# Output projection of eight linear-attention blocks in token order, its norm read without a forward transpose, and the feed-forward before them run inside their first steps

## The chip, the cores and the metric

The kernel runs on one core of one Trainium2 chip. The metric is the time of one execution in microseconds on the device. TensorE multiplies matrices, VectorE, ScalarE and GpSimd (POOL in the rows) work element by element, SyncE (SP) starts transfers. Each engine works through its own instructions in the order of its program; semaphores tie the engines together.

## The reference, cut to what matters

The input has 8 x 512 tokens of 128 values, in float32. An attention over the 16 heads of each token with a norm comes first, then a gated feed-forward (hidden 384) with a norm, then eight blocks, then a mixture of 64 experts with a norm. The change is in the feed-forward and the blocks:

```python
# feed-forward
h = silu(x @ wg.T) * (x @ wu.T)
x = layernorm(x + h @ wd.T)                     # eps 1e-5
x0 = x                                          # added again after the blocks
# blocks
for i in range(8):
    residual = x
    Q = elu(x @ Wq[i] + bq[i]) + 1
    K = elu(x @ Wk[i] + bk[i]) + 1
    value = x @ Wv[i] + bv[i]
    KV = sum_over_tokens(K * value)             # per sequence of 512 and channel
    Ksum = sum_over_tokens(K)
    V = Q * KV / (Q * Ksum + 1e-6)
    attn_out = gelu(V @ Wo[i] + bo[i])
    x = ln(attn_out + residual) * ln1_s[i] + ln1_b[i]
    residual = x
    h = gelu(x @ W1[i] + b1[i])                 # 512 hidden
    x = ln(gelu(h @ W2[i] + b2[i]) + residual) * ln2_s[i] + ln2_b[i]
```

## The kernel before, in words

The activations lie in SBUF as `xt`, channels on the 128 partitions and 4096 tokens along the free dimension, in 8 chunks of 512 tokens, one per sequence. Stage A (attention), stage B (`stage_b`, feed-forward) and stage CD (`stage_cd`: blocks, routing, experts, sum) follow one another, with a barrier of all engines between them.

Stage B is a loop of 8 + 4 steps over chunks: gate and up products into two banks each (L497, L500), silu on ScalarE (L526), their product on VectorE (L546), the down product (L510), the residual (L554), and a norm. A norm is made of helpers: `norm_fwd` (L426) turns a chunk to tokens on partitions with four TensorE transposes; `norm_stats` on VectorE takes statistics (L433, L438); `norm_rstd` on GpSimd adds eps and takes the power −1/2 (L444, L446); `norm_apply` on VectorE subtracts and scales out of PSUM (L453, four instructions); `norm_back` (L462) transposes back. GpSimd then copies the result to `xt0`.

The blocks are a loop of 69 steps over 64 items (block, chunk). Step s works on several items at once, each at another lag: item s does q, k, v (L784 to L788) and elu; item s − 1 (`A_WO`) the output projection; s − 2 (`A_N1`) the first norm; s − 3 (`A_W1`) the hidden product (L754); s − 4 (`A_W2`) W2 (L829); s − 5 (`A_N2`) the second norm. The order within a step, written out by hand on each engine:

- TensorE: forward transposes of the first norm; q, k, v; W2; forward transposes of the second norm; back transposes of the first; half of the hidden products; output projection (L859); the other half; back transposes of the second norm.
- ScalarE: table load for exp and ln (L973); exp of q and of k (L978, L981); ln and exp for 1/(Q Ksum + eps) (L986, L989); table load for gelu (L991); gelu of W2 (L1011); two hidden gelus (L957); gelu of the output projection with its bias (L1032); two hidden gelus; eviction of the finished x (L1039).
- VectorE: statistics of the first norm; `wo_kv` = Wo scaled by KV (L1139); the two eq operations (L1146, L1148); apply of the first norm; clamp of ek (L1167); qf (L1172); statistics of the second norm; kf (L1197); x1 (L1204); apply of the second norm; kv (L1220).
- GpSimd: rstd of the first norm; qz (L1379); residual addition after W2 (L1396); rstd of the second norm; residual addition after the output projection (L1404).

The output projection is computed with channels on partitions, `wo_kv` standing and 512 tokens moving:

```python
pe.matmul(b_g[:], wo_kv[:, c % 2, :], qz[:, c % 2, :], start=True, stop=True).then_inc(wo_done, 1)
...
act.activation(g1[:], b_g[:], ACT.Gelu_apprx_tanh, bias=k.wo[:, g % 2, D:D + 1]).then_inc(g1_done, 1)
...
pool.tensor_tensor(L1.y[:, c % 2, :], g1[:], k.xt[:, at(c)], ALU.add).then_inc(L1.y_ready, 1)
```

SyncE loads the weights of block g (`load_block`, six transfers) after `x_ready` says that block g − 2 is done, and clears a part of a DRAM buffer behind each.

Of the kernel before, what the change touches and what calls it, by code (L numbers as in the profile page):

```python
# [13 lines left out]
P = 128  # L14
# [22 lines left out]
O_LN1 = D + 1  # L37
# [38 lines left out]
class Shared:  # L76


    def __init__(self, nc, ctx):
# [16 lines left out]
        self.wqkv, self.wo = sb("wqkv", [P, 2, W1COLS]), sb("wo", [P, 2, D + 1])  # L96
# [304 lines left out]
class Norm:  # L401


    def __init__(self, nc, ctx, sem, name, fwd_bank, back_bank, eps, xn=None, ring=2, y=None):
        sb = lambda n, s: ctx.enter_context(nc.sbuf_tensor(f"{name}_{n}", s, F32))
        self.fwd, self.back, self.eps, self.ring = fwd_bank, back_bank, eps, ring
        self.mark, self.y = sb("mark", [P, 1]), sb("y", [P, 2, CH]) if y is None else y
        self.st, self.mv = sb("st", [P, TPC, 6]), sb("mv", [P, TPC, 2])
        self.var, self.rstd = sb("var", [P, TPC]), sb("rstd", [P, 2, TPC])
        self.xn = sb("xn", [P, 2, TPC, D]) if xn is None else xn  # L410
        self.y_ready, self.fwd_done, self.stat_done, self.aggr_done, self.var_done, self.rstd_done, \
            self.xn_done, self.back_done = (sem(f"{name[2:]}_{n}") for n in (
                "y_ready", "fwd_done", "stat_done", "aggr_done", "var_done", "rstd_done", "xn_done", "back_done"))
# [7 lines left out]

def norm_fwd(pe, k, L, n, c):
    pe.wait_ge(L.y_ready, n + 1)
    wait_older(pe, L.xn_done, n, 1)
    for j in range(TPC):
        mm = pe.transpose(L.fwd[:, j * D:(j + 1) * D], L.y[:, c % 2, j * D:(j + 1) * D], k.ident[:])  # L426
    mm.then_inc(L.fwd_done, 1)


def norm_stats(dve, k, L, n, c):  # L430
    dve.wait_ge(L.fwd_done, n + 1)
    for j in range(TPC):
        st = dve.bn_stats(L.st[:, j, :], L.fwd[:, j * D:(j + 1) * D])  # L433
    st.then_inc(L.stat_done, 1)
    dve.wait_ge(L.stat_done, n + 1)
# [3 lines left out]
    ag.then_inc(L.aggr_done, 1)  # L439


def norm_rstd(pool, k, L, n, c):
    pool.wait_ge(L.aggr_done, n + 1)
    pool.tensor_tensor(L.var[:], L.mv[:, :, 1], L.eps[:], ALU.add).then_inc(L.var_done, 1)  # L444
    pool.wait_ge(L.var_done, n + 1)
# [3 lines left out]
def norm_apply(dve, k, L, n, c):  # L449
    dve.wait_ge(L.rstd_done, n + 1)  # L450
# [15 lines left out]
def stage_b(nc, k, a):  # L466


    with ExitStack() as ctx:
        sb = lambda n, s, t=F32: ctx.enter_context(nc.sbuf_tensor("b_" + n, s, t))  # L470
        sem = cleared_later(nc, ctx, "b_")
        w = sb("w", [P, 3 * HIDDEN])
        sg, h = sb("sg", [P, 2, CH]), sb("h", [P, 2, NJ, CH])
# [1020 lines left out]
```

## Time and profile before

| what | value |
|---|---|
| median of 3 runs | 1286.6 us (1285.41 to 1287.77) |
| profiled execution, its own time | 1287.02 us |
| its span, first to last instruction | 1284.0 us |
| busy in the span | TensorE 93%, VectorE 77%, ScalarE 65%, GpSimd 54% |
| mean granted clock of TensorE | 0.955 |

The profile is of one execution. Times in it are microseconds from the span's start, durations of one instruction are partly nanoseconds. A line of a timeline merges successive instructions of one kind; its length runs to the modelled end of the last, so the pitch of two lines is told by their starts. Idle time in brackets stands before the instruction, with what ended it.

### The profile page before, as it was taken

The page shows a single profiled execution, that of the slowest core. Times are in us where ns is not written, and L with a number is a line of the kernel's source. Part 1 is how long each engine was busy: PE and PEld are TensorE (multiplying, and loading weights), DVE is VectorE, ACT ScalarE, POOL GpSimd, SP SyncE. Part 2 cuts the span into 40 slices and gives each one's busy share as a digit, 9 for nine tenths or more (in the row PEclk, how much of TensorE's full clock was granted, in tenths as well). Part 3 has the DMA queues.
Part 4 walks back from the last instruction along what each step waited for, and adds up shares of the span by engine and source line. Part 5 has one row for each costly group of instructions (what it writes and reads, how often), then busy time and mean ns, then how long its engine had stood idle before and what let it go on. Part 6 is the DMA issues. An engine that isn't in the chain of part 4 may idle for free. (4 is left out here: it accounts for less than half of the span.)

```text
span 1284.0 us, 19315 instructions
## 1 busy us (share of the span) xinstructions
PE 1189.2 (93%) x5225; PEld 721.5 (56%) x5225; DVE 992.8 (77%) x3345; ACT 829.9 (65%) x1342; POOL 693.0 (54%) x848
## 2 busy tenths in 40 slices
PE   6999979958999999999999999999999997669967
PEld 5888854423545545545555455554554554548867
DVE  6999955546888888888888888888888877866446
ACT  2444432247788887887878878888788775535335
POOL 4887840224555545455555454554545576657775
PEclk9999989969999999999999999999999999679669
DMA  2000000040000200200200200200200020326553
GB/s 92 2 1 2 2 26 1 0 156 1 1 1 3 89 1 1 91 0 1 91 1 1 91 1 1 91 1 1 96 1 1 1 72 12 59 72 200 165 179 94
DMA packets 41881, 54.52 MB, mean 42 GB/s; under 512 B 13573, under 2 KB 31463, under 8 KB 41776
## 3 DMA queue, kind: packets, MB, share of 16 engines
q1 hardware_dynamic: 34608, 41.49, 10.3%
q0 software_dynamic: 7168, 11.81, 3.2%
q8 instruction: 44, 0.72, 0.2%
q14 instruction: 61, 0.50, 0.1%
HBM read 39.37 MB, written 24.66 MB: 50 GB/s over the span
## 5 line engine op out<-in xcount | busy, mean ns | idle before, releaser
L754 PE MATMUL bank<-xt,wf 128*128 128x512 f32 x512 | 241.0, 593 | 1.5 <-ACT c_second L957 1.5
L957 ACT ACTIVATE c_second<-bank,wf 128x512 f32<-128x512 f32 x256 | 175.5, 687 | 96.0 <-PE bank L754 82.6
L829 PE MATMUL bank<-c_second,wf 128*128 128x512 f32 x512 | 230.2, 592 | 0.0
L453 DVE TENSOR_SCALAR c_third<-bank,c_ln_mv,c_ln_rstd 128x128 f32<-128x128 f32 x512 | 174.6, 403 | 18.4 <-POOL c_ln_rstd L446 15.3
L433 DVE BATCH_NORM_STATS2 c_ln_st<-bank 128x6 f32<-128x128 f32 x512 | 113.9, 285 | 74.6 <-PE bank L426 74.6
L829 PEld LDWEIGHTS bank<-c_second,wf 128*128 128x128 f32 x512 | 97.0, 190 | 120.5 <-issue 120.5
L754 PEld LDWEIGHTS bank<-xt,wf 128*128 128x128 f32 x512 | 92.1, 190 | 94.0 <-issue 93.2
L446 POOL TENSOR_TENSOR c_ln_rstd<-c_ln_var,mhalf 128x4 f32<-128x4 f32 x128 | 132.3, 1033 | 10.0
L1379 POOL TENSOR_TENSOR c_first<-c_first 128x512 f32<-128x512 f32 x64 | 81.0, 1265 | 101.6 <-ACT c_first L989 101.6
L1396 POOL TENSOR_TENSOR c_third<-c_third,xt 128x512 f32<-128x512 f32 x64 | 81.9, 1280 | 75.5 <-ACT c_third L1011 75.5
L1404 POOL TENSOR_TENSOR c_third<-c_third,xt 128x512 f32<-128x512 f32 x64 | 81.5, 1273 | 64.5 <-ACT c_third L1032 64.5
L444 POOL TENSOR_TENSOR c_ln_var<-c_ln_mv,eps 128x4 f32<-128x4 f32 x128 | 27.3, 213 | 140.0 <-DVE c_ln_mv L438 140.0
L426 PEld LDWEIGHTS bank<-ident,c_third 128*128 128x128 f32 x512 | 59.2, 142 | 58.6 <-issue 45.4
L1167 DVE TENSOR_SCALAR c_first<-c_first 128x512 f32<-128x512 f32 x64 | 87.1, 1361 | 0.8 <-ACT c_first L981 0.8
L426 PE MATMUL bank<-ident,c_third 128*128 128x128 f32 x512 | 79.7, 279 | 8.3 <-POOL c_third L1404 5.1
L973 ACT ACT_TABLE_LOAD x65 | 83.4, 1283 | 2.6 <-PEq L157 1.5
L462 PEld LDWEIGHTS bank<-ident,c_third 128*128 128x128 f32 x512 | 62.0, 141 | 39.4 <-issue 35.5
L991 ACT ACT_TABLE_LOAD x65 | 83.4, 1283 | 1.1
L462 PE MATMUL bank<-ident,c_third 128*128 128x128 f32 x512 | 77.9, 275 | 5.5 <-DVE c_third L453 5.5
L784 PE MATMUL bank<-xt,wqkv 128*128 128x512 f32 x128 | 68.0, 613 | 3.3 <-PEq L157 2.3
L859 PE MATMUL bank<-c_first,c_wo_kv 128*128 128x512 f32 x128 | 66.5, 601 | 4.4 <-POOL c_first L1379 4.4
L216 PE MATMUL bank<-ident,a_prod 128*128 128x128 f32 x512 | 63.7, 279 | 6.8 <-issue 4.0
(223 smaller groups left out, 2523.9 us busy)
## 6 DMA issues: line engine op xcount, KB each, us to landing
contrib<-zeros SPq DMA_DIRECT2D x32, 512.0 KB, 5.0
c_first<-in_wgu SPq DMA_DIRECT2D x32, 192.0 KB
c_first<-in_wd SPq DMA_DIRECT2D x32, 96.0 KB
wf<-in_w SPq DMA_DIRECT2D x8, 258.0 KB, 2.9
wf<-in_w SPq DMA_DIRECT2D x8, 256.5 KB, 3.0
xt<-in_xt SPq DMA_DIRECT2D x8, 256.0 KB, 5.1
rows<-base SPq DMA_DIRECT2D x8, 256.0 KB, 4.9
out<-c_third SPq DMA_DIRECT2D x32, 64.0 KB, 1.8
```

The source lines that it names most:

```text
L426: mm = pe.transpose(L.fwd[:, j * D:(j + 1) * D], L.y[:, c % 2, j * D:(j + 1) * D], k.ident[:])
L433: st = dve.bn_stats(L.st[:, j, :], L.fwd[:, j * D:(j + 1) * D])
L446: pool.tensor_tensor(L.rstd[:, c % 2, :], L.var[:], k.mhalf[:], ALU.pow).then_inc(L.rstd_done, 1)
L453: ts = dve.tensor_scalar(L.xn[:, c % L.ring, j, :], L.fwd[:, j * D:(j + 1) * D], L.mv[:, j, 0:1], L.rstd[:, c % 2, j:j + 1], ALU.subtract, ...
L462: mm = pe.transpose(L.back[:, j * D:(j + 1) * D], L.xn[:, c % L.ring, j, :], k.ident[:])
L754: pe.matmul(b_h[j % 2][:], k.wf1[:, g % 2, j * P:(j + 1) * P], k.xt[:, at(c)], start=True, stop=True).then_inc(hp_done, 1)
L829: mm = pe.matmul(b_g[:], k.wf2[:, g % 2, j * D:(j + 1) * D], h[:, c % 2, j, :], start=j == 0, stop=j == NF - 1)
L957: act.activation(h[:, c % 2, j, :], b_h[j % 2][:], ACT.Gelu_apprx_tanh, bias=k.wf1[:, g % 2, FF + j:FF + j + 1]).then_inc(hg_done, 1)
L973: act.preload_act_table_set(EXP_LN_SET)
L991: act.preload_act_table_set(GELU_SET)
L1167: dve.tensor_scalar(ek[:], ek[:], 1.0, None, ALU.min).then_inc(ekmin_done, 1)
L1396: pool.tensor_tensor(L2.y[:, c % 2, :], g2[:], k.xt[:, at(c)], ALU.add).then_inc(L2.y_ready, 1)
```

## The change

- The output projection is turned: for each of four token tiles `qz` stands and `wo_kv` moves (`out_product`), so tokens are on partitions. Its bias, now along the free dimension, is added by VectorE out of PSUM (`out_bias`, behind the second norm's apply and ahead of kv); ScalarE's gelu works in place on the sum (`out_gelu`).
- The first norm reads that sum from SBUF (`token_major`); its four forward transposes are gone.
- The residual that it needs is kept in token order: the second norm (in the feed-forward, its norm) writes into `kept`, the space of `k.base`, and GpSimd multiplies by ln2's scale (one step later, `A_RES` = 6) and adds ln2's bias (two steps later), both from `by_column`, a broadcast copy of bo, ln2_s, ln2_b that `load_block` brings as a seventh transfer. The load of block g waits for those additions too.
- Stage B is no stage of its own: chunk c of it runs in the steps from c − 4 of the blocks' loop, which now begins at −4. It has one bank for gate and one for up. In steps with feed-forward work the orders differ, and steps 0 to 3 have a third table load for silu.
- Semaphores are merged (several steps of one chain count on one), with the waits on other counts.

```diff
 def norm_stats(dve, k, L, n, c):
-    dve.wait_ge(L.fwd_done, n + 1)
+    dve.wait_ge(L.y_ready if L.token_major else L.fwd_done, n + 1)
     for j in range(TPC):
-        st = dve.bn_stats(L.st[:, j, :], L.fwd[:, j * D:(j + 1) * D])
+        st = dve.bn_stats(L.st[:, j, :], L.tile(c, j))
...
+    def tile(self, c, j):
+        cols = slice(j * D, (j + 1) * D)
+        return self.y[:, c % 2, cols] if self.token_major else self.bank[:, cols]
...
-        ts = dve.tensor_scalar(L.xn[:, c % L.ring, j, :], L.fwd[:, j * D:(j + 1) * D], L.mv[:, j, 0:1],
+        ts = dve.tensor_scalar(L.xn[:, c % L.ring, j, :], L.tile(c, j), L.mv[:, j, 0:1],
                                L.rstd[:, c % 2, j:j + 1], ALU.subtract, ALU.mult)
...
-                        (k.wf1, a["w2"], slice(O_F1, O_F2)), (k.wf2, a["w2"], slice(O_F2, O_LN2)), (k.ln2, a["w2"], slice(O_LN2, W2COLS))):
+                        (k.wf1, a["w2"], slice(O_F1, O_F2)), (k.wf2, a["w2"], slice(O_F2, O_LN2)), (k.ln2, a["w2"], slice(O_LN2, W2COLS)),
+                        (k.by_column, a["wr"], slice(0, 3 * D))):
...
-        L1 = Norm(nc, ctx, sem, "c_ln1", b_fwd, b_back, k.eps6, xn=quad(part(third, 2, 2)), y=pair(part(third, 0, 2)))
-        L2 = Norm(nc, ctx, sem, "c_ln2", b_fwd, b_back, k.eps6, xn=quad(part(third, 6, 2)), y=pair(part(third, 4, 2)))
+        kept = k.base[:].rearrange("p (c j) d -> p c j d", j=TPC)
+        column = lambda g, i: k.by_column[:, g % 2, i * D:(i + 1) * D].unsqueeze(1).to_broadcast([P, TPC, D])
+        L1 = Norm(nc, ctx, sem, "c_ln1", None, b_back, k.eps6, quad(part(third, 2, 2)), 2, pair(part(third, 0, 2)), token_major=True)
+        L2 = Norm(nc, ctx, sem, "c_ln2", b_fwd, b_back, k.eps6, kept, NC, pair(part(third, 4, 2)))
...
+        A_WO, A_N1, A_W1, A_W2, A_N2, A_RES = 1, 2, 3, 4, 5, 6
+        HEAD = 4
+        chunk = lambda s, lag: s + HEAD - lag if 0 <= s + HEAD - lag < NC else None
...
                 if g >= 2:
-                    sp.wait_ge(x_ready, NC * g)
+                    sp.wait_ge(x_ready, NC * (g - 1))
+                    sp.wait_ge(res_done, 2 * NC * (g - 1))
                 load_block(sp, k, a, g)
...
+            def out_product(s):
+                if i := item(s, A_WO):
+                    n, g, c = i
+                    pe.wait_ge(wokv_done, n + 1)
+                    pe.wait_ge(qz_done, n + 1)
+                    done(pe, g2_done, s, A_W2 if chunk(s, 0) is None else A_W2 + 1)
...
+                    for j in range(TPC):
+                        mm = pe.matmul(b_g[:, j * D:(j + 1) * D], qz[:, c % 2, j * TILE:(j + 1) * TILE], wo_kv[:, c % 2, :], start=True, stop=True)
+                    mm.then_inc(wo_done, 1)
...
-                if i := item(s, A_N1):
-                    n, g, c = i
-                    done(pe, L2.xn_done, s, A_N2 + 1)
-                    norm_fwd(pe, k, L1, n, c)
...
+                if (c := chunk(s, 3)) is not None:
...
+                    norm_back(pe, k, B, c, c)
+                if (c := chunk(s, 2)) is not None:
...
+                    norm_fwd(pe, k, B, c, c)
+                if (c := chunk(s, 0)) is not None:
+                    gate_up(c, 0)
+                if (c := chunk(s, 1)) is not None:
...
+                    for j in range(NJ):
...
+                        mm = pe.matmul(b_g[:], fw[:, 2 * HIDDEN + j * P:2 * HIDDEN + (j + 1) * P], fh[:, c % 2, j, :], start=j == 0, stop=j == NJ - 1)
...
+                if (c := chunk(s, 0)) is not None:
+                    gate_up(c, 1)
+                    out_product(s)
+                    gate_up(c, 2)
...
                 w1_half(s, 0)
+                if chunk(s, 0) is None:
+                    out_product(s)
                 w1_half(s, 2)
...
+            def out_gelu(s):
+                if i := item(s, A_WO):
+                    n, g, c = i
+                    act.wait_ge(zb_done, n + 1)
+                    act.activation(g1[:], g1[:], ACT.Gelu_apprx_tanh).then_inc(g1_done, 1)
...
                 gelu_half(s, 0)
-                if i := item(s, A_WO):
...
-                    act.activation(g1[:], b_g[:], ACT.Gelu_apprx_tanh, bias=k.wo[:, g % 2, D:D + 1]).then_inc(g1_done, 1)
+                if chunk(s, 0) is None:
+                    out_gelu(s)
                 gelu_half(s, 2)
...
+            def out_bias(s):
+                if i := item(s, A_WO):
+                    n, g, c = i
+                    dve.wait_ge(wo_done, n + 1)
+                    done(dve, L1.y_ready, s, A_WO + 1)
+                    dve.tensor_tensor(chunks(g1), chunks(b_g[:]), column(g, 0), ALU.add).then_inc(zb_done, 1)
...
                     norm_apply(dve, k, L2, n, c)
+                if chunk(s, 0) is None:
+                    out_bias(s)
                 if i := item(s, 0):
...
+                if (i := item(s, A_RES + 1)) and i[1] < BLOCKS - 1:
+                    n, g, c = i
+                    pool.wait_ge(res_done, 2 * n + 1)
+                    pool.tensor_tensor(kept[:, c, :, :], kept[:, c, :, :], column(g, 2), ALU.add).then_inc(res_done, 1)
...
-                    pool.tensor_tensor(L1.y[:, c % 2, :], g1[:], k.xt[:, at(c)], ALU.add).then_inc(L1.y_ready, 1)
+                    pool.tensor_tensor(chunks(L1.y[:, c % 2, :]), chunks(g1), kept[:, c, :, :], ALU.add).then_inc(L1.y_ready, 1)
+                if (i := item(s, A_RES)) and i[1] < BLOCKS - 1:
+                    n, g, c = i
...
+                    pool.wait_ge(L2.back_done, n + 1)
+                    pool.tensor_tensor(kept[:, c, :, :], kept[:, c, :, :], column(g, 1), ALU.mult).then_inc(res_done, 1)
```

On GpSimd the addition of ln2's bias stands behind the first norm's rstd, and the multiplication at the step's end, behind the residual addition that was L1404. On the other engines what the diff does not show keeps its place.

## Rows read from the trace of the kernel before

**Rows 1.** Windows, 400 us of the blocks: window, length, busy PE, PEld, DVE, ACT, POOL, clock.
```profile
400.00:800.00 400.00, 399.07 (x1304) 201.84 (x1303) 336.93 (x1178) 325.15 (x426) 202.09 (x228) 1.00 0.08 30
```

**Rows 2.** Timeline of TensorE, one step: start, length (us), engine, line, operation, count.
```profile
611.84 1.02 PE L784 MATMUL bank<-xt,wqkv 128*128 128x512 f32 x2
...
620.45 1.02 PE L859 MATMUL bank<-c_first,c_wo_kv 128*128 128x512 f32 x2
...
623.02 0.60 PE L462 MATMUL bank<-ident,c_third 128*128 128x128 f32 x4
623.65 0.63 PE L426 MATMUL bank<-ident,c_third 128*128 128x128 f32 x4
624.11 1.02 PE L784 MATMUL bank<-xt,wqkv 128*128 128x512 f32 x2
```

**Rows 3.** Timeline of ScalarE, same step; in brackets: idle before it, releaser.
```profile
611.54 0.77 ACT L1039 ACTIVATE xt<-bank,ln 128x512 f32<-128x512 f32 x1
612.33 1.28 ACT L973 ACT_TABLE_LOAD   x1
613.63 0.69 ACT L978 ACTIVATE c_first<-bank,wqkv 128x512 f32<-128x512 f32 x1
614.21 0.68 ACT L981 ACTIVATE c_first<-bank,wqkv 128x512 f32<-128x512 f32 x1
...
615.62 0.63 ACT L989 ACTIVATE c_first<-c_first 128x512 f32<-128x512 f32 x1
616.27 1.28 ACT L991 ACT_TABLE_LOAD   x1
618.06 0.69 ACT L1011 ACTIVATE c_third<-bank,wf 128x512 f32<-128x512 f32 x1 [0.50 <-PE bank L829]
...
621.51 0.69 ACT L1032 ACTIVATE c_third<-bank,wo 128x512 f32<-128x512 f32 x1 [0.17 <-PE bank L859]
```

**Rows 4.** Timeline of GpSimd in the same step.
```profile
616.33 1.26 POOL L1379 TENSOR_TENSOR c_first<-c_first 128x512 f32<-128x512 f32 x1 [1.52 <-ACT c_first L989]
618.82 1.26 POOL L1396 TENSOR_TENSOR c_third<-c_third,xt 128x512 f32<-128x512 f32 x1 [1.23 <-ACT c_third L1011]
620.04 0.20 POOL L444 TENSOR_TENSOR c_ln_var<-c_ln_mv,eps 128x4 f32<-128x4 f32 x1
```

**Rows 5.** Timeline of VectorE in the same step.
```profile
614.35 0.43 DVE L1146 TENSOR_SCALAR c_first<-c_first 128x512 f32<-128x512 f32 x1 [0.77 <-ACT c_first L978]
...
616.43 1.45 DVE L1167 TENSOR_SCALAR c_first<-c_first 128x512 f32<-128x512 f32 x1
...
619.49 0.37 DVE L438 BATCH_NORM_AGGREGATE c_ln_mv<-c_ln_st 128x2 f32<-128x6 f32 x4
...
621.37 1.37 DVE L453 TENSOR_SCALAR c_third<-bank,c_ln_mv,c_ln_rstd 128x128 f32<-128x128 f32 x4 [0.15 <-POOL c_ln_rstd L446]
622.66 0.74 DVE L1220 SCALAR_TENSOR_TENSOR c_first<-bank,wqkv,c_first 128x512 f32<-128x512 f32 x1
```

**Rows 6.** Timeline of VectorE in step 1 of the blocks.
```profile
275.77 0.42 DVE L1167 TENSOR_SCALAR c_first<-c_first 128x512 f32<-128x512 f32 x1
```

**Rows 7.** Groups by line, VectorE, whole run: busy us, mean ns | idle before.
```profile
L546 DVE TENSOR_TENSOR b_h<-b_sg,bank 128x512 f32<-128x512 f32 x24 | 16.5, 688 | 23.2 <-PE bank L500 21.3 <-issue 1.0 <-ACT b_sg L526 0.9
L1139 DVE TENSOR_SCALAR c_wo_kv<-wo,c_kvsum 128x128 f32<-128x128 f32 x64 | 16.3, 255 | 0.1
```

**Rows 8.** Timeline of TensorE among the experts.
```profile
1158.16 1.06 PE L891 MATMUL bank<-wsd,c_third 96*128 96x128 f32 x8
```

**Rows 9.** Timeline of TensorE from stage B to the blocks' step 6.
```profile
185.82 2.08 PE L497 MATMUL bank<-xt,b_w 128*128 128x512 f32 x2 [2.11 <-DVE b_w L535]
...
217.18 1.02 PE L497 MATMUL bank<-xt,b_w 128*128 128x512 f32 x2
...
278.45 2.04 PE L859 MATMUL bank<-c_first,c_wo_kv 128*128 128x512 f32 x2 [2.73 <-POOL c_first L1379]
...
329.01 1.02 PE L784 MATMUL bank<-xt,wqkv 128*128 128x512 f32 x2
```

More of the change, by code:

```diff
@@ L655, in stage_cd @@
         mask = side[:].bitcast(BF16)[:, :, :, 2 * E:3 * E]
+        fw = side[:].rearrange("p c j w -> p (c j w)")[:, 0:3 * HIDDEN]
+        fh = fourth[:].rearrange("p (r j w) -> p r j w", r=2, j=NJ)
+        fs = pair(part(sixth, 0, 2))
+        B = Norm(nc, ctx, sem, "c_ffn", b_fwd, b_back, k.eps5, kept, NC, pair(part(fifth, 0, 2)))
+        (fw_done, proj_done, fsilu_done, fh_done, down_done, ffn_ready, copied) = map(
+            sem, "fw_done proj_done fsilu_done fh_done down_done ffn_ready copied".split())
         got_mask = got.bitcast(BF16)[:, :, 2 * (D + E):2 * (D + E) + E]
@@ L751, in w1_half @@
                     for j in (first, first + 1):
+                        if n == 0 and j == 0:
+                            pe.wait_ge(fh_done, NC * NJ)
                         if n >= 1 or j >= 2:
@@ L989, in _ @@
                     act.activation(z[:], lz[:], ACT.Exp, scale=-1.0).then_inc(z_done, 1)
-                if s <= N:
+                if (c := chunk(s, 0)) is not None:
+                    if (c_ := chunk(s, 3)) is not None:
+                        ffn_evict(c_)
+                    if c == 0 or s >= 0:
+                        act.preload_act_table_set(SILU_SET)
+                    for j in range(NJ):
+                        m = NJ * c + j
+                        act.wait_ge(proj_done, 2 * m + 1)
+                        if m >= 2:
+                            act.wait_ge(fh_done, m - 1)
+                        act.activation(fs[:, m % 2, :], b_h[0][:], ACT.Silu).then_inc(fsilu_done, 1)
+                elif (c := chunk(s, 3)) is not None:
+                    ffn_evict(c)
+                if 0 <= s <= N:
                     act.preload_act_table_set(GELU_SET)
+                if chunk(s, 0) is not None:
+                    out_gelu(s)
                 if (c := of(r, 2, NC)) is not None:
@@ L1129, in _ @@
                     d_constants()
-                if i := item(s, A_N1):
+                mixed = chunk(s, 1) is not None
+                if (i := item(s, A_N1)) and not mixed:
                     n, g, c = i
@@ L1160, in _ @@
                     i.then_inc(mv_done, 1)
-                if i := item(s, A_N1):
+                if (i := item(s, A_N1)) and not mixed:
                     n, g, c = i
@@ L1379, in _ @@
                     pool.tensor_tensor(qz[:, c % 2, :], qf[:, c % 2, :], z[:], ALU.mult).then_inc(qz_done, 1)
+                if (c := chunk(s, 2)) is not None:
+                    norm_rstd(pool, k, B, c, c)
+                if (i := item(s, A_N1)) and mixed:
+                    n, g, c = i
+                    norm_rstd(pool, k, L1, n, c)
                 if (c := of(r, 2, NC)) is not None:
-                    pool.wait_ge(top_done, c + 1)
+                    pool.wait_ge(top_done, 2 * c + 1)
                     pool.tensor_tensor(side[:, c, :, 0:E], lg[:, c % 4, :, :], m8[:, c % 4, :, 0:1].to_broadcast([P, TPC, E]), ALU.subtract)\
```

373 lines of the change are left out of this document (177 added, 196 removed).

## The prediction

> **What bounds the kernel now.** I read the windows first, to find the stage that holds the time, then the timeline of one step on each engine, and last the starts of the stages. In the blocks TensorE is busy 399.07 of 400 us [rows 1], and one step follows the next after 624.11 − 611.84 = 12.27 us [rows 2]. The reader is to see that the four transposes of the first norm (L426) are the last thing before the next step's first product: the back transposes start at 623.02, L426 only at 623.65, and the q product at 624.11 [rows 2]. VectorE is busy 336.93 us in the same 400, 10.3 us a step [rows 1]. ScalarE runs one unbroken file from the eviction at 611.54 to the end of the second table load, then waits for W2's product until 618.06, and its gelu of the output projection, L1032 at 621.51, follows L859, which started at 620.45 [rows 2, 3]. So today ScalarE waits only for TensorE, and every wait of one step ends at TensorE's file.
>
> **The change, TensorE.** Removed: the four forward transposes of the first norm and the wait in front of them. Without them q could follow the back transposes, which take about 0.44 us as L426 does from 623.65 to 624.11 in 0.46 [rows 2]: 623.02 + 0.44 = 623.46 instead of 624.11, 0.65 us less, so a step of 11.62 us if TensorE stayed the bound. The output product becomes four products of 128 columns. The nearest row, eight instructions of 128 columns, takes 1.06 us [rows 8] where L859's two of 512 take 1.02 [rows 2]: no change.
>
> **The change, the loop that closes.** The bias leaves ScalarE's gelu, because it now lies along the free dimension, and becomes a VectorE addition (`out_bias`) that stands behind the second norm's apply. `out_gelu` waits for it, and ScalarE's two last gelus, the eviction and all of the next step stand behind `out_gelu`. Going round from one `out_gelu`, at t = 0, each price from a row of before:
>
> - three gelus to the eviction: 3 × 0.58, the pitch from 613.63 to 614.21 [rows 3] = 1.74;
> - from the eviction's start to the GELU load's start 616.27 − 611.54 = 4.73, and a load's pitch 613.63 − 612.33 = 1.30 [rows 3]: the gelu of W2 starts at 7.77. The EXP eq comes at 3.83, and z ends at 1.74 + 615.62 + 0.63 − 611.54 = 6.45;
> - from that gelu to the addition L1396 on GpSimd 618.82 − 618.06 = 0.76 [rows 3, 4]: 8.53;
> - the second norm's rstd stands behind that addition on GpSimd, 620.04 − 618.82 = 1.22 [rows 4], and the apply behind the rstd, 621.37 − 620.04 = 1.33 [rows 4, 5]: 11.08;
> - the four applies until the next VectorE instruction, 622.66 − 621.37 = 1.29 [rows 5]: 12.37;
> - the bias addition, PSUM and SBUF to SBUF, 512 columns: no such line exists before. The nearest row is L546, 0.69 [rows 7]; bounds are an SBUF-only operation of 512 columns, 0.43, and L1220, 0.74 [rows 5]. I take 0.69, and 0.05 for the hand-over: 13.11.
>
> So a step cannot be shorter than 13.1 us, 0.84 longer than today, although TensorE has less to do. Each link is an order in a queue or a wait, so nothing hides it; the unknown addition moves it by −0.26 or +0.05.
>
> **The change, the port.** The residual is now kept in token order, and GpSimd gets two more operations of 128x512 a step, the addition of ln2's bias (behind the first norm's rstd) and the multiplication (last). At L1396's 1.26 [rows 4] they fit GpSimd's time. But while GpSimd's L1379 runs from 616.33 [rows 4], VectorE's clamp of ek (L1167, SBUF to SBUF) takes 1.45 us [rows 5] where the same line took 0.42 with GpSimd idle [rows 6]: it stands until the other ends. L1220, with one operand in PSUM, takes 0.74 while GpSimd's next addition runs [rows 5]. So SBUF-only scalar operations on VectorE and GpSimd's additions exclude each other, and the first norm's applies, which read PSUM today, now read SBUF and join them. The Trainium skill, "SBUF — State Buffer", section "Who interferes with whom", says the same of one-input VectorE operations in a two-port mode: whichever engine starts first holds the shared pair for its whole instruction. The trace agrees (1.45 against 0.42), and by that rule the bias addition, with one operand in SBUF, stays free.
>
> In the new step the eq clamp is ready at 3.83 + 0.69 + 0.05 = 4.57. The two eq operations (0.43 each [rows 5]), the four applies (about 0.25 each, L1139 [rows 7]) and the ek clamp (0.42) make 2.3 us; GpSimd's ln2 addition, ready at about 4.8, and qz, ready at 6.5, make 2.52. All in one file end at 9.4.
> - If VectorE keeps its turn: GpSimd has 4.57 + 2.3 + 2.52 = 9.4 behind it before L1396, which was due at 8.53: +0.9, a step of 14.0.
> - If GpSimd gets each release: the ek clamp ends at 9.4, the second norm's statistics 1.98 later (from 616.43 + 1.45 to 619.49 + 0.37 [rows 5]) at 11.4, rstd 1.33, applies 1.29, bias 0.74: 14.8. If L1396 also gets in ahead of the clamp, 16.0.
> - Without any collision, 13.1.
>
> I take 14.2, nearer the first, because the eq clamp is ready 0.25 us before GpSimd's addition. By the Trainium skill's rule above alone the clamp, first to start, would hold the port and the step would be 14.0, the time 1361; the rows leave open who gets a release, so their bounds stand.
>
> **The change, the feed-forward.** The diff also runs the old stage B in four head steps and the first block steps. Before, from the first product of stage B at 185.82 to step 6 of the blocks at 329.01 [rows 9] were 143.2 us, fill and drain included. Now the head's four steps cost what they cost before, 217.18 − 185.82 = 31.4 [rows 9], plus 1 because gate and up have one bank each: step 0 at 218. A mixed step has VectorE's 10.3 plus three hidden products, the residual and the bias, 5 × 0.69: 13.8 at most; the first two lack a norm. I take six steps of 14.1, hand-overs and the third table load of 1.3 us included, so step 6 at 303, 26 us earlier. Bounds: 11.6 each (TensorE alone), 41 us earlier; 13.8 + 3.45 each, 8 us.
>
> **At nothing:** merged semaphores (the same waits on other counts); the seventh weight load and its later issue, in step 8g − 2, covered by more than a step before block g needs it (some 12 us late if that cover went, seven times: 84 us); the copy to xt0, moved; GpSimd's own time; the drain, which has no residual operations.
>
> **Sum.** 58 steps from 6 to 63: 58 × (14.2 − 12.27) = +112, minus 26: the span goes from 1284.0 to 1370; the profiled execution took 1287.02, 3.0 more than its span (the median of the runs is 1286.6): 1373 us.
>
> **Rivals.**
> 1. The loop closes but the port costs nothing (13.1): 58 × 0.84 = 49, minus 26: 1310. For it: the operations are short and may interleave; against it: L1167's 1.45.
> 2. GpSimd gets each release, 14.8 to 16.0: 1287 − 26 + 147 to 216, 1408 to 1477. For it: VectorE's eq operations wait for one another, which leaves releases.
> 3. TensorE's clock. After an idle time of 2.73 us the pair L859 took 2.04 us [rows 9] instead of 1.02 [rows 2]: 1.2 in place of 2.4 GHz. With 11.6 of 14.2 us busy, gaps of up to 1.4 us are left. If that were enough, q, k, v (2.6 us at full clock) would double and bring W2's gelu 1 us later: a step of 15.2, 1287 − 26 + 170 = 1431. Against it: the gaps are half as long.
> 4. The other side: `out_gelu` does not hold ScalarE up and TensorE stays the bound, 11.62 a step: 58 × 0.65 = 38 and 26 less, 1223. The place is the wait of `out_gelu`; it decides if the loop comes to less than 12.27, so 0.84 shorter than the rows make it. Only a bias that hardly takes time would bring that near.
>
> **How the numbers follow.** My forecast (a step of 13.5 to 14.6: 1332 to 1396) has 0.45; rival 1 0.17; rival 2 0.26; rival 3 0.05; rival 4 0.06; no change, a loop near 12.7, 0.01. That leaves slower 0.93, same 0.01, faster 0.06, at the 0.2% that a measurement of this kernel can tell from nothing. The range, 1306 to 1442, holds rival 1 almost whole, the forecast, the lower half of rival 2 and rival 3.
>
> **What would show it.** In the profile after: the blocks' step between 13.5 and 14.6 us; TensorE below 90% busy there; `out_gelu` idle some 3 us before it, released by VectorE's bias; the bias right behind the second norm's applies; the ek clamp or the eq operations, or GpSimd's ln2 addition, stretched by a microsecond; step 0 near 218 us and step 6 near 303. I am wrong if `out_gelu` still follows TensorE, or if TensorE is 99% busy with a step under 12 us.

## The result, and the profile after

The kernel before took 1286.76 us (1285.41 to 1287.77, four runs on the same chip), the changed one 1382.57 us (1379.97 to 1383.82, four runs): a ratio of 1.0743, 95% interval 1.0724 to 1.0762. The profiled span went from 1284.0 to 1378.3 us. The forecast was 1373.

The windows of the kernel after, 400 us of the blocks (columns as in [rows 1]):

```profile
450.00:850.00 400.00, 342.63 (x1202) 176.73 (x1202) 330.11 (x1060) 276.84 (x372) 252.63 (x258) 1.00 0.07 24
```

TensorE was busy 399 of 400 us [rows 1]; now it is busy 343, at a granted clock of 1.00 still. No engine is full. A stretch like that is set by a loop of waits, and the timeline shows which. One step of the kernel after, all engines (idle before and its releaser in brackets):

```profile
656.15 1.02 PE L729 MATMUL bank<-xt,wqkv 128*128 128x512 f32 x2
656.17 0.63 ACT L938 ACTIVATE c_third<-c_third 128x512 f32<-128x512 f32 x1 [2.46 <-DVE c_third L1128]
...
657.85 0.78 ACT L1029 ACTIVATE xt<-bank,ln 128x512 f32<-128x512 f32 x1
...
660.66 0.43 DVE L1154 TENSOR_SCALAR c_first<-c_first 128x512 f32<-128x512 f32 x1 [0.96 <-ACT c_first L958]
660.87 1.34 POOL L1401 TENSOR_TENSOR base<-base,c_third 128x512 f32<-128x512 f32 x1
...
661.12 1.38 DVE L1156 TENSOR_SCALAR c_first<-c_first 128x512 f32<-128x512 f32 x1
...
662.43 2.08 DVE L456 TENSOR_SCALAR c_third<-c_third,c_ln_mv,c_ln_rstd 128x128 f32<-128x128 f32 x4
...
662.64 1.26 POOL L1417 TENSOR_TENSOR c_first<-c_first 128x512 f32<-128x512 f32 x1 [0.43 <-ACT c_first L969]
...
663.88 0.69 ACT L1006 ACTIVATE c_third<-bank,wf 128x512 f32<-128x512 f32 x1
664.42 0.41 DVE L1175 TENSOR_SCALAR c_first<-c_first 128x512 f32<-128x512 f32 x1
664.65 1.32 POOL L1439 TENSOR_TENSOR c_third<-c_third,xt 128x512 f32<-128x512 f32 x1 [0.74 <-ACT c_third L1006]
...
666.40 0.37 DVE L441 BATCH_NORM_AGGREGATE c_ln_mv<-c_ln_st 128x2 f32<-128x6 f32 x4
...
666.85 0.20 POOL L447 TENSOR_TENSOR c_ln_var<-c_ln_mv,eps 128x4 f32<-128x4 f32 x1 [0.89 <-DVE c_ln_mv L441]
...
668.18 1.37 DVE L456 TENSOR_SCALAR base<-bank,c_ln_mv,c_ln_rstd 128x128 f32<-128x128 f32 x4
669.47 0.68 DVE L1128 TENSOR_TENSOR c_third<-bank,c_third 128x512 f32<-128x512 f32 x1
...
670.16 1.02 PE L729 MATMUL bank<-xt,wqkv 128*128 128x512 f32 x2
670.18 0.63 ACT L938 ACTIVATE c_third<-c_third 128x512 f32<-128x512 f32 x1 [2.46 <-DVE c_third L1128]
```

The step is 670.16 − 656.15 = 14.01 us (12.27 before [rows 2]). Read it from one `out_gelu` (L938, 656.17) to the next (670.18). ScalarE waits 2.46 us ahead of it for VectorE's bias (L1128), where L1032 waited 0.17 for TensorE [rows 3]. The bias follows the second norm's applies (L456 out of PSUM, into `base`), these follow the rstd (L447), and here is the link that the eye must not miss: L447 waits 0.89 us for VectorE's statistics (L441), although GpSimd's addition L1439 had ended. The statistics are late because VectorE was held up twice at 661 to 664 us: the second eq operation, L1156, took 1.38 us beside GpSimd's L1401 (the addition of ln2's bias), and the four applies of the first norm took 2.08 beside L1417 (qz). From the first eq operation at 660.66 to the statistics VectorE works without a break, so all of this delay reaches L441.

Where the span went, from the starts of TensorE's stages in the kernel after (those of before are [rows 9]):

```profile
184.07 2.08 PE L670 MATMUL bank<-xt,c_side 128*128 128x512 f32 x2 [2.19 <-DVE c_side L1131]
...
216.92 1.02 PE L729 MATMUL bank<-xt,wqkv 128*128 128x512 f32 x2
...
314.32 1.02 PE L729 MATMUL bank<-xt,wqkv 128*128 128x512 f32 x2
...
341.60 1.02 PE L729 MATMUL bank<-xt,wqkv 128*128 128x512 f32 x2
361.50 1.02 PE L729 MATMUL bank<-xt,wqkv 128*128 128x512 f32 x2
...
1118.63 1.02 PE L729 MATMUL bank<-xt,wqkv 128*128 128x512 f32 x2
```

Step 6 begins at 314.32 instead of 329.01: 14.7 us won. From step 6 to step 63, the last, are 804.3 us; before, from 329.01 to 1029.06, they were 700.0: 104.3 lost. From there to the end are 259.7 us instead of 254.9: 4.7 lost. Together −14.7 + 104.3 + 4.7 = +94.3, the difference of the spans.

### The profile page after: what moved, and what is told of

Its sections match the earlier page's. It is cut to its first block and busy times, and to the rows that moved or that the text cites. A ratio compares the mean times of both kernels' runs of the same rounds, so it can differ in the third digit from the quotient of the medians.

```text
span 1378.3 us, 19691 instructions
## 1 busy us (share of the span) xinstructions
PE 1172.1 (85%) x5353; PEld 719.0 (52%) x5353; DVE 1064.4 (77%) x3409; ACT 817.1 (59%) x1346; POOL 839.7 (61%) x960
## 5 line engine op out<-in xcount | busy, mean ns | idle before, releaser
L686 PE MATMUL bank<-xt,wf 128*128 128x512 f32 x512 | 244.9, 601 | 1.6 <-ACT c_second L927 1.5
L800 PE MATMUL bank<-c_second,wf 128*128 128x512 f32 x512 | 233.2, 599 | 3.5 <-DVE c_fifth L1191 3.5
L1451 POOL TENSOR_TENSOR c_third<-c_third,base 128x512 f32<-128x512 f32 x64 | 81.1, 1268 | 179.2 <-ACT c_third L938 179.2
L800 PEld LDWEIGHTS bank<-c_second,wf 128*128 128x128 f32 x512 | 97.8, 192 | 125.2 <-issue 124.8
L465 PE MATMUL bank<-ident,c_third 128*128 128x128 f32 x256 | 40.6, 282 | 116.8 <-DVE c_third L456 116.8
L456 DVE TENSOR_SCALAR c_third<-c_third,c_ln_mv,c_ln_rstd 128x128 f32<-128x128 f32 x256 | 130.0, 567 | 3.1 <-POOL c_ln_rstd L449 3.0
L938 ACT ACTIVATE c_third<-c_third 128x512 f32<-128x512 f32 x64 | 40.3, 630 | 147.7 <-DVE c_third L1128 147.7
L686 PEld LDWEIGHTS bank<-xt,wf 128*128 128x128 f32 x512 | 88.7, 193 | 66.9 <-issue 65.6
L436 DVE BATCH_NORM_STATS2 c_ln_st<-c_third 128x6 f32<-128x128 f32 x256 | 55.7, 281 | 83.2 <-POOL c_third L1451 83.2
L1439 POOL TENSOR_TENSOR c_third<-c_third,xt 128x512 f32<-128x512 f32 x64 | 84.7, 1323 | 48.1 <-ACT c_third L1006 48.1
L1417 POOL TENSOR_TENSOR c_first<-c_first 128x512 f32<-128x512 f32 x64 | 81.3, 1270 | 50.3 <-ACT c_first L969 50.3
L456 DVE TENSOR_SCALAR base<-bank,c_ln_mv,c_ln_rstd 128x128 f32<-128x128 f32 x256 | 87.5, 405 | 14.1 <-POOL c_ln_rstd L449 11.5
L465 PEld LDWEIGHTS bank<-ident,c_third 128*128 128x128 f32 x256 | 27.3, 142 | 131.3 <-issue 131.3
L697 PEld LDWEIGHTS bank<-c_wo_kv,c_first 128*128 128x128 f32 x512 | 68.0, 194 | 32.1 <-issue 31.9
L1156 DVE TENSOR_SCALAR c_first<-c_first 128x512 f32<-128x512 f32 x64 | 78.0, 1219 | 2.2
L447 POOL TENSOR_TENSOR c_ln_var<-c_ln_mv,eps 128x4 f32<-128x4 f32 x128 | 27.4, 214 | 84.3 <-DVE c_ln_mv L441 84.3
L1154 DVE TENSOR_SCALAR c_first<-c_first 128x512 f32<-128x512 f32 x64 | 27.3, 427 | 62.1 <-ACT c_first L958 62.1
L1401 POOL TENSOR_TENSOR base<-base,c_third 128x512 f32<-128x512 f32 x56 | 75.0, 1339 | 0.0
```

Of the source, the lines that this page charges most:

```text
L456: ts = dve.tensor_scalar(L.xn[:, c % L.ring, j, :], L.tile(c, j), L.mv[:, j, 0:1], L.rstd[:, c % 2, j:j + 1], ALU.subtract, ALU.mult)
L686: pe.matmul(b_h[j % 2][:], k.wf1[:, g % 2, j * P:(j + 1) * P], k.xt[:, at(c)], start=True, stop=True).then_inc(hp_done, 1)
L800: mm = pe.matmul(b_g[:], k.wf2[:, g % 2, j * D:(j + 1) * D], h[:, c % 2, j, :], start=j == 0, stop=j == NF - 1)
L1156: dve.tensor_scalar(eq[:], eq[:], 1.0, None, ALU.add).then_inc(eqstep_done, 1)
L1401: pool.tensor_tensor(kept[:, c, :, :], kept[:, c, :, :], column(g, 2), ALU.add).then_inc(res_done, 1)
L1417: pool.tensor_tensor(qz[:, c % 2, :], qf[:, c % 2, :], z[:], ALU.mult).then_inc(qz_done, 1)
```

## The experiments

Twelve kernels ran, all made from the changed one, each timed beside the kernel before on the same chip. Ratios are to the kernel before, with 95% intervals. Line numbers in a timeline are those of that run's own kernel.

**bias_early.** Does the place of the bias set the loop?

```diff
+                if chunk(s, 0) is None:
+                    out_bias(s)
                 if i := item(s, A_N2):
                     n, g, c = i
                     norm_apply(dve, k, L2, n, c)
-                if chunk(s, 0) is None:
-                    out_bias(s)
```

> The bias addition moved ahead of the second norm's apply on VectorE. Theory of the loop (the step is a ring that runs from the gelu of the output projection through ScalarE's file and the two norms back to the bias behind the apply): the ring loses the four applies, 1.29 us, but the ek clamp and qf before the statistics stay late by the port, so a step of 12.7 to 12.9 instead of 14.0, 57 steps x 1.2 = 68 us less than 1383: 1310 to 1318. Rival, VectorE's own file with its stalls is the bound and the place of the bias in it is the same to it: a step of 14.0, 1383.

1320.17 us (1.0263, 1.0235 to 1.0290), a step of 12.98. The rival, no change, falls: the place of one addition on VectorE is worth 62 us. Step and time lie just above what was expected, and in this order VectorE still has held-up operations (L1154 1.39 us beside L1401, the applies 2.07 beside L1417).

**residual_apart.** GpSimd's two residual operations (L1401 and L1457) go behind the second norm's rstd, where VectorE's operations have at most one operand in SBUF.

```diff
-                if (i := item(s, A_RES + 1)) and i[1] < BLOCKS - 1:
...
                 if i := item(s, A_N2):
                     n, g, c = i
                     norm_rstd(pool, k, L2, n, c)
+                if (i := item(s, A_RES + 1)) and i[1] < BLOCKS - 1:
+                    n, g, c = i
+                    pool.wait_ge(res_done, 2 * n + 1)
+                    pool.tensor_tensor(kept[:, c, :, :], kept[:, c, :, :], column(g, 2), ALU.add).then_inc(res_done, 1)
+                if (i := item(s, A_RES)) and i[1] < BLOCKS - 1:
...
                 if i := item(s, A_WO):
```

> GpSimd's two residual operations moved to the stretch between the second norm's rstd and the first norm's residual addition, where VectorE reads PSUM; nothing else. Theory: the eq operations and the applies no longer meet GpSimd's addition, the statistics of the second norm come before the addition behind W2's gelu ends, and the ring has only what it has without the port: 13.1 us a step, 57 x 0.9 = 51 us less, 1332. Rival, the port's stalls are beside the ring: no change, 1383 within 4.

1323.33 us (1.0291, 1.0265 to 1.0316), a step of 13.03; the time is 9 us below the expected 1332, in part because the step is 0.07 shorter and because steps 8 to 10, which make the routing's constants (below), take 42.6 us, 3.5 more than three steady ones, where the changed kernel pays 6.3 more. This is the loop by itself. Its timeline, with the two operations in another place (qz is L1413 here):

```profile
709.69 1.28 POOL L1448 TENSOR_TENSOR base<-base,c_third 128x512 f32<-128x512 f32 x1
709.82 0.68 DVE L1128 TENSOR_TENSOR c_third<-bank,c_third 128x512 f32<-128x512 f32 x1
...
710.53 0.63 ACT L938 ACTIVATE c_third<-c_third 128x512 f32<-128x512 f32 x1 [3.42 <-DVE c_third L1128]
...
715.48 0.43 DVE L1156 TENSOR_SCALAR c_first<-c_first 128x512 f32<-128x512 f32 x1
715.82 1.11 DVE L456 TENSOR_SCALAR c_third<-c_third,c_ln_mv,c_ln_rstd 128x128 f32<-128x128 f32 x4
...
717.00 1.39 POOL L1413 TENSOR_TENSOR c_first<-c_first 128x512 f32<-128x512 f32 x1 [1.52 <-ACT c_first L969]
...
718.24 0.69 ACT L1006 ACTIVATE c_third<-bank,wf 128x512 f32<-128x512 f32 x1
...
719.00 1.28 POOL L1435 TENSOR_TENSOR c_third<-c_third,xt 128x512 f32<-128x512 f32 x1 [0.61 <-ACT c_third L1006]
...
720.24 0.20 POOL L447 TENSOR_TENSOR c_ln_var<-c_ln_mv,eps 128x4 f32<-128x4 f32 x1
```

L1156 takes 0.43 and the four applies 1.11 where they took 1.38 and 2.08, and L447 no longer waits for the statistics but stands right behind the addition. From L938 to W2's gelu are 7.71 us, to the addition 8.47, to L447 9.71: the terms 7.77, 8.53 and 9.75 of the prediction, one after the other.

**rstd_first.** GpSimd's second rstd goes ahead of the residual addition after W2 (L1439).

```diff
+                if i := item(s, A_N2):
+                    n, g, c = i
+                    norm_rstd(pool, k, L2, n, c)
                 if i := item(s, A_W2):
...
                     pool.tensor_tensor(L2.y[:, c % 2, :], g2[:], k.xt[:, at(c)], ALU.add).then_inc(L2.y_ready, 1)
-                if i := item(s, A_N2):
-                    n, g, c = i
-                    norm_rstd(pool, k, L2, n, c)
```

> On GpSimd the second norm's rstd put ahead of the addition behind W2's gelu; nothing else. Theory: in the kernel after, that rstd waits 0.89 us for VectorE's statistics and not for the addition, so the swap gains nothing: 1383 within 4. Rival, the ring still runs through the addition (as the prediction had it): the rstd starts earlier by up to the 0.9 that the port adds, a step of 13.1 to 13.5 and 1332 to 1355.

1374.80 us (1.0689, 1.0663 to 1.0715); the steady step is 14.01, unchanged. So in the changed kernel the addition is not what the rstd waits for; it waits for VectorE, as the 0.89 of L447 said. The time, 8 us less than without the edit, is below the expected 1379 to 1387 all the same. The two profiled executions are 3.4 us apart: step 6 begins 3.2 us later than in the changed kernel, steps 6 to 10 take 3.2 less, and the stretch from the start of step 63 to the end takes 3.2 less. Why, was not followed up.

**bias_early_residual_apart.** Both edits together.

> Both: the bias ahead of the second norm's apply, and the residual's operations in the stretch behind the second norm's rstd. Theory: the ring opens (eq, applies, ek clamp unblocked, statistics done near 8.9 us after the gelu, bias near 10.9) and is shorter than TensorE's work, so TensorE is the bound again at 11.6 to 11.8 us a step: 57 x 2.3 = 131 us less than 1383, 1245 to 1260, faster than before the change. Rival, VectorE's file is the bound at 12.3 or more a step: 1285 or more.

1279.55 us over seven runs (0.9946, 0.9929 to 0.9962): faster than the kernel before, but the step is 12.27, not 11.7. A loop that the prediction did not have takes over. The same timeline of this kernel:

```profile
714.25 1.05 PE L697 MATMUL bank<-c_wo_kv,c_first 128*128 128x128 f32 x8
...
715.34 0.69 DVE L1128 TENSOR_TENSOR c_third<-bank,c_third 128x512 f32<-128x512 f32 x1 [0.31 <-PE bank L697]
715.95 1.36 DVE L456 TENSOR_SCALAR base<-bank,c_ln_mv,c_ln_rstd 128x128 f32<-128x128 f32 x4
...
717.46 0.63 PE L465 MATMUL bank<-ident,base 128*128 128x128 f32 x4 [0.43 <-DVE base L456]
```

The apply now stands behind the bias, the bias behind the output product (L697), and TensorE's own file behind the apply: L465 waits, then q, k, v, W2, a hidden half and the next product follow in order. TensorE is its own releaser, by way of VectorE. The rival, a full VectorE, is not what sets the step: VectorE waits 0.31 us ahead of the bias, and is busy 319 of 400 us of the blocks.

**rstd_first_residual_apart.** Rstd first, and the residual operations behind it.

> The second norm's rstd ahead of the addition behind W2's gelu, and the residual's operations behind that addition; the bias stays behind the apply. Theory: the swap alone moved no step, because the port's stalls kept the statistics late; with the stalls gone (13.03 a step) the ring runs through the addition again, and the swap takes part of its 1.22 us out: 12.1 to 12.3 a step, 1277 to 1290. Rival, the swap is worth nothing with or without the stalls: 13.03, 1323.

1345.93 us (1.0469, 1.0450 to 1.0488), a step of 13.55: 56 us above the expected range, and above the rival's 1323 too. GpSimd's order is now rstd, two residual operations, the addition after W2, the addition after the output projection:

```profile
707.03 1.26 POOL L1437 TENSOR_TENSOR base<-base,c_third 128x512 f32<-128x512 f32 x1
...
708.25 1.28 POOL L1443 TENSOR_TENSOR base<-base,c_third 128x512 f32<-128x512 f32 x1
...
709.49 1.26 POOL L1448 TENSOR_TENSOR c_third<-c_third,xt 128x512 f32<-128x512 f32 x1
...
710.72 1.26 POOL L1457 TENSOR_TENSOR c_third<-c_third,base 128x512 f32<-128x512 f32 x1
...
712.01 0.88 DVE L436 BATCH_NORM_STATS2 c_ln_st<-c_third 128x6 f32<-128x128 f32 x4 [2.29 <-POOL c_third L1457]
...
714.92 2.06 DVE L456 TENSOR_SCALAR c_third<-c_third,c_ln_mv,c_ln_rstd 128x128 f32<-128x128 f32 x4 [0.45 <-POOL c_ln_rstd L449]
```

The four stand in one row, VectorE waits 2.29 us for the last, the first norm comes late, and its applies run into qz again (2.06).

**bias_early_product_first.** To free the loop of L697: the output product ahead of both hidden halves on TensorE, on top of the two edits.

```diff
-                w1_half(s, 0)
                 if chunk(s, 0) is None:
                     out_product(s)
+                w1_half(s, 0)
                 w1_half(s, 2)
```

> The bias ahead of the apply and the residual's operations apart, as in the run at 12.27 a step, and on TensorE the output product ahead of both halves of the hidden products. Theory: at 12.27 the ring left is output product, bias, apply, back transposes, next step; with the product 1.7 us earlier it is covered and TensorE's own work, 11.6 us, is the bound: 11.65 to 11.8 a step, 57 x 0.55 = 31 us less than 1280, 1245 to 1253. Rival, the turned product costs TensorE more than it shows and 12.27 is its own work: 1280.

1287.26 us over ten runs (1.0009, 0.9999 to 1.0020), a step of 12.35: missed. In its timeline the product waits for W2's gelu, which holds the bank that both write (L697 at 715.63, [0.15 <-ACT c_third L1006]), and the hidden products queue behind it: ScalarE then waits 2.23 us for them. One loop was traded for another of about its length.

**constants_early.** The routing's constants (d_constants, at step 8 on VectorE, with copies on GpSimd at step 9) are made in the head steps.

```diff
-                if s == NC:
+                if s == -HEAD:
                     d_constants()
...
-                if s == NC + 1:
+                if s == -HEAD + 1:
```

> The kernel after, with the routing's constants (17 small VectorE operations in step 8, eight GpSimd copies in step 9) moved to the head, steps -4 and -3, where VectorE waits; nothing else. Theory: they were covered before the change and lie in the open ring now, since steps 8 to 10 take 48.3 us where three steady ones take 42.0: 5 to 7 us less, 1376 to 1378. Rival, the slow step 8 is the start of a new block's weights or the ring settling: 1383 within 2.

1372.89 us (1.0683, 1.0664 to 1.0703): 9.7 less than without the edit, where 5 to 7 were expected. Steps 8 to 10, 48.3 us in the changed kernel, take 42.0: 6.3 us are the constants'. The rest is not clearly the edit's in the two profiled executions, which are 7.1 us apart: steps 3 to 5 take 2.5 us less, where the runs differ in TensorE's clock (below), and step 6 1.0 less, but step 0 begins 2.8 later.

**best_constants_early.** The same on top of bias_early_product_first.

> The early bias, the residual apart, the output product first and the constants in the head. Theory: as without the constants' move, less 4 to 6 us: 1240 to 1248. Rival for the constants: no difference to the run without their move.

1279.21 us (0.9946, 0.9927 to 0.9965): 8 less than without, but 31 above the expected range, which had taken the step of 11.7 over.

**gelu_last.** If two hidden gelus stand in the loop behind `out_gelu`, putting them ahead should shorten it.

```diff
                 gelu_half(s, 0)
+                gelu_half(s, 2)
                 if chunk(s, 0) is None:
                     out_gelu(s)
-                gelu_half(s, 2)
```

> Changed kernel with one edit: on ScalarE the gelu of the output projection stands behind both of the last hidden gelus instead of ahead of them. If the loop out_gelu, two gelus, eviction, loads, W2's gelu, GpSimd, apply, bias sets the step, it loses the two gelus, 2 x 0.58 = 1.16 us: a step of 12.85 us and a time of 1382.6 - 57 x 1.16 = 1316 us (1308 to 1326). Rival: the file of VectorE and GpSimd at their shared port sets the step by itself: it stays near 14.0 us, 1375 to 1385.

1506.9 us (1.1720, 1.1684 to 1.1755), steps of 15.2 to 16.7: both theories missed. `out_gelu` now stands behind the hidden products, these behind the first norm's back transposes and applies, and the applies behind the statistics of the previous `out_gelu`: a longer loop, and the collision lies in it. TensorE's granted clock over 400 us of the blocks falls to 0.92, and in the step below the hidden products behind the applies (L686) take 3.40 us, where they take 1.88 in the changed kernel's step above. The timeline (qz is L1417):

```profile
717.23 1.27 POOL L1401 TENSOR_TENSOR base<-base,c_third 128x512 f32<-128x512 f32 x1
717.29 3.99 DVE L456 TENSOR_SCALAR c_third<-c_third,c_ln_mv,c_ln_rstd 128x128 f32<-128x128 f32 x4 [0.91 <-POOL c_ln_rstd L449]
...
718.46 1.26 POOL L1417 TENSOR_TENSOR c_first<-c_first 128x512 f32<-128x512 f32 x1
...
719.68 1.26 POOL L1439 TENSOR_TENSOR c_third<-c_third,xt 128x512 f32<-128x512 f32 x1
...
721.42 0.84 PE L465 MATMUL bank<-ident,c_third 128*128 128x128 f32 x4 [2.81 <-DVE c_third L456]
...
722.05 3.40 PE L686 MATMUL bank<-xt,wf 128*128 128x512 f32 x4
```

Four applies that take 1.11 us alone take 3.99 beside three GpSimd operations in a row, none of which is longer than 1.27.

**residual_apart_gelu_last.** The same order with the residual operations apart and the constants early.

> Changed kernel with three edits: GpSimd's two residual operations behind the second norm's rstd, the gelu of the output projection behind both last hidden gelus, and the constants of the routing made in the head steps. With the loop at 13.03 us less the two gelus' 1.16 the step would be 11.9 us, above TensorE's own 11.62; against the 12.27 us of the version with both the early bias and the residual operations apart (1279.6) that is 57 x 0.37 = 21 less, and the constants 8 less: 1251 us (1244 to 1262). Rival: another loop (TensorE's products, the apply and the back transposes) stands at 12.3 whatever is done to the bias: 1270 us or more.

1329.04 us (1.0333, 1.0305 to 1.0362), a step of 13.15: the rival's side, by another loop than it named and well above its 12.3. It is the loop of gelu_last; one collision is left in it, the applies beside qz:

```profile
718.79 2.20 DVE L456 TENSOR_SCALAR c_third<-c_third,c_ln_mv,c_ln_rstd 128x128 f32<-128x128 f32 x4 [0.91 <-POOL c_ln_rstd L449]
...
718.87 1.27 POOL L1413 TENSOR_TENSOR c_first<-c_first 128x512 f32<-128x512 f32 x1
```

The applies take 2.20 instead of 1.11. The first of them began 0.08 us ahead of qz, and yet it was the one that was held, for 1.43 us, while qz took 1.27.

**bias_early_apart_constants.** Early bias, residual operations apart, constants early, nothing else.

> Changed kernel with the bias ahead of the second norm's apply, the residual operations behind the second norm's rstd, and the constants of the routing in the head steps: the 1279.6 us of the first two edits less the 8 to 10 that the constants cost: 1270 to 1272 us. Rival: with a step that TensorE's products set, the constants were hidden as before: 1279.

1271.56 us (1270.66 to 1273.18; 0.9887, 0.9859 to 0.9915), a step of 12.27: as expected, the fastest of all, and 15 us below the kernel before. The rival, that TensorE's loop hides the constants again, falls: it is 8 us below bias_early_residual_apart, whose step 8 takes 17.7 us.

**q_ahead_of_back.** On top of it, from step 8 on, the next item's q product ahead of the second norm's back transposes, to fill TensorE's wait there.

```diff
+                if s >= NC:
+                    q_product(s + 1)
                 if i := item(s, A_N2):
...
                     norm_back(pe, k, L2, n, c)
```

> The version of 1271.6 us (bias ahead of the apply, residual operations apart, constants in the head) with one edit on TensorE: from step 8 on the next item's q product stands ahead of the second norm's back transposes. If the loop of product, bias, apply, back transposes and the TensorE file behind them sets the step of 12.27 us, TensorE's idle time in front of the back transposes (0.43 us) and the hand-overs around it go under the q product: a step near TensorE's own work, 11.62 to 11.85 us, and a time of 1271.6 - 57 x 0.55 = 1240 us (1232 to 1252). Rival: the eviction, which now comes 0.4 us later behind the back transposes, delays ScalarE's exps and W2's gelu and closes another loop: 12.2 us or more, 1268 or more.

1276.25 us (0.9926, 0.9903 to 0.9950), 5 more than without and 24 above the expected range: the rival's side, though by another loop than the eviction's that it named. The steps alternate between 11.65 and 12.7 to 13.4. Two steps of this kernel show why (qz is L1421):

```profile
706.94 1.11 DVE L456 TENSOR_SCALAR c_third<-c_third,c_ln_mv,c_ln_rstd 128x128 f32<-128x128 f32 x4
...
707.96 1.55 POOL L1421 TENSOR_TENSOR c_first<-c_first 128x512 f32<-128x512 f32 x1 [1.06 <-ACT c_first L977]
...
719.04 2.06 DVE L456 TENSOR_SCALAR c_third<-c_third,c_ln_mv,c_ln_rstd 128x128 f32<-128x128 f32 x4 [0.45 <-POOL c_ln_rstd L449]
...
719.67 1.35 POOL L1421 TENSOR_TENSOR c_first<-c_first 128x512 f32<-128x512 f32 x1 [0.66 <-ACT c_first L977]
```

In the first step the applies are nearly through when qz starts, and the whole step takes TensorE's own 11.65. In the next step VectorE waits 0.45 for the rstd, the applies meet qz, and TensorE waits 0.88 us for them. The mean from step 8 on is 12.34. Every other step at 11.65 bears out that TensorE's wait ahead of the back transposes was what set 12.27.

## Why the prediction was right, and where it was not

**The loop.** It closes as predicted: `out_gelu` waits for the bias, the bias stands behind the second norm's applies, and these behind the rstd. The prices that the working took from before hold too: from `out_gelu` to W2's gelu 7.71 us (7.77 predicted), to the addition 8.48 (8.53), applies to bias 1.29 (1.29), the bias itself 0.68 (0.69), bias to `out_gelu` 0.71 (0.74). One link fails in the changed kernel: from the addition to the rstd are 2.20 us (664.65 to 666.85) instead of 1.22, because the loop no longer runs through W2's gelu and that addition; it leaves ScalarE at the EXP of q and runs through VectorE (next point). residual_apart, with nothing in the loop's way, steps by 13.03 where the working gave 13.11. bias_early shows the bias's place as its cause.

**Rival 1** (13.1 us, a free port) is what residual_apart built; in the changed kernel the port was not free. **Rival 2** (GpSimd gets each release) named what happened at the port, but its 14.8 to 16.0 us were too long. **Rival 4** (TensorE stays the bound) needed a loop below 12.27, and **rival 3** a lower clock in the blocks; the granted clock in the blocks is 1.00.

**The port.** The size was right, 14.01 beside 14.2, but the order that the prediction took was not. It leaned on "VectorE keeps its turn", because the eq clamp is ready 0.25 us ahead of GpSimd's addition. It was (660.66 and 660.87), and the clamp was not held (0.43). But the second eq operation waits for the clamp's end, and by then GpSimd was already waiting: it got that release, and L1156 took 1.38. The applies had begun 0.21 us ahead of qz, and qz still took its 1.26 at once, so it got in behind the first of the four: the second took 1.31 us, the other three some 0.33 each. So the step that failed is the choice between the two bullets, and the chain was that of the other one, "GpSimd gets each release": ek clamp, statistics, rstd, applies, bias. What made it 14.0 and not 14.8 is one term: the prediction had the clamp end at 9.4 after two full GpSimd operations (2.52); it ended at 664.83, t = 8.66, since the two collisions cost VectorE 0.95 (1.38 − 0.43) and 0.97 (2.08 − 1.11). With the prediction's own further terms, 8.66 + 1.98 + 1.33 + 1.29 + 0.74 = 14.0. That 14.2 lay so near was luck in part: it was drawn towards 14.0 from the wrong chain. Of the operations that might be stretched, the prediction named the right one in the second eq operation; the ek clamp took 0.41, and GpSimd's addition 1.34.

The Trainium skill, "SBUF — State Buffer", section "Who interferes with whom", has the engine that issues first hold the shared pair for the whole instruction. The trace of the changed kernel agrees (1.38 against 0.43, with L1401 begun 0.25 us ahead of L1156, and GpSimd's operation only 0.08 longer than L1396's 1.26 [rows 4]). By the starts in the trace it does not hold in residual_apart_gelu_last, where an apply begun 0.08 us ahead of qz was held. In residual_apart the bias, with one operand in SBUF, took 0.68 inside GpSimd's L1448 (709.82 and 709.69 in its rows), as the section's rule for at most one SBUF input has it. What the prediction drew from that rule, 14.0 by an unbroken turn of VectorE, came out by another chain.

**The feed-forward.** Mis-sized: 26 us won were predicted, 14.7 came. The four head steps cost 216.92 − 184.07 = 32.8 (32.4 predicted); the six mixed steps cost 97.4 us, not 84.6: steps 0 to 2 take 40.7 (42.3 predicted), steps 3 to 5 take 56.7. Of the 14.7, 1.8 lie ahead of the feed-forward, whose first product starts at 184.07 instead of 185.82; in constants_early and rstd_first it starts at 185.6 and 185.7. The windows of after, steps 3 and 4 of the blocks:

```profile
257.57:277.58 20.01, 18.05 (x55) 8.48 (x54) 14.02 (x47) 10.83 (x15) 6.65 (x9) 0.91 0.00 1
277.58:298.43 20.85, 17.33 (x50) 8.44 (x48) 10.22 (x37) 9.19 (x13) 5.03 (x7) 0.84 0.00 0
```

VectorE, which the prediction took for the bound of a mixed step (13.8), is busy 14.0 and 10.2 of some 20 us: the steps are made of waits between engines, and in step 4 TensorE stands 3.52 us ahead of W2's product (L800, for VectorE's L1191). The prediction's 0.3 a step for hand-overs and a table load was far too small in steps 3 to 5. A part of it is TensorE's clock, 0.91 and 0.84 granted in these two: in constants_early, at 1.00, they take 18.5 and 18.2 us. Which of the waits sets the rest was not tried.

**At nothing.** The drain was not nothing: +4.7 us from the start of step 63. It holds step 63, which the prediction counted with the blocks, and the loop goes on in it for the items that are left: from W2's product of step 63 to that of step 67 are 45.5 us before and 48.7 in the changed kernel. In residual_apart, with the port free, they are 48.7 as well; with the bias ahead of the apply they are 44.4, in bias_early (a step of 12.98) as in bias_early_apart_constants (12.27). So 3 of the 4.7 us are the same loop through the bias; the other 1.6, behind it, were not looked into. The constants were not named at all. Before, step 8, which makes them, took 12.85 against 12.27, so they cost 0.6 us. In the changed kernel VectorE is in the loop, nothing covers them, and steps 8 to 10 take 48.3 instead of 42.0. The merged semaphores, the seventh load and the copy show in no steady step: from step 11 on every one takes 14.00 to 14.02 us.

**The sum.** Blocks 104.3 us (112 predicted, with step 63, which here counts in the drain), feed-forward −14.7 (−26), drain 4.7 (0). Some 6 of the 104.3 are the constants, so the steady steps alone gave 98. Three misses of −8, +11 and +5 cancel in part, so that 1373 lies only 0.7% below 1382.6; that closeness is luck.

## What to carry to other kernels

When work moves off the engine that is the bound, walk the loop that its new place closes, link by link: here its links, but for the meetings at the port, were to be had from the trace of before, and they came to 0.84 us more than the step of before. Each loop that is cut shows the next, so try order edits in pairs: either of two (bias_early, residual_apart) brought the kernel from 1383 to about 1320 us, both to 1280. And when an engine stops being full, ask what its file had covered until then, such as constants that are made in one step.

## What the runs showed of the hardware

- A GpSimd operation that had begun beside a VectorE operation held the next one, although VectorE had work in its file: behind a semaphore between two VectorE instructions (L1156, 1.38 us instead of 0.43) and between two applies with no wait between them (1.31 instead of 0.33). In gelu_last three GpSimd operations in a row held VectorE for nearly all their time (3.99 us for applies of 1.11), and took 1.27, 1.26 and 1.26 themselves.
- The four 128x128 subtract-and-scale operations take 1.11 us out of SBUF alone and 1.37 out of PSUM: here reading SBUF was the faster way where no GpSimd operation of 128x512 overlapped, and the slower (2.06 to 2.20) where one did.
- The idle time ahead of a product did not by itself tell its clock. After the same 3.52 us of idle, L800's eight instructions took 6.54 us in the changed kernel (a granted clock of 0.84 over that step) and 3.67 in constants_early (1.00), where TensorE's products ahead of it, L686, had run at 3.85 us for eight instead of 5.34.
